# Moving-average products of self attention per head on 32 partitions, with a block-diagonal state, in place of padded queries

## The diff under test

The near products are made per head: the 32 partitions of a head in `ka` and `qa` are multiplied directly, four tiles of 128 into one bank per head, two heads alternating in two banks. The mask works on a head's 512 columns. The state is kept in a block-diagonal tile `state` that is zeroed once and into whose diagonal blocks ScalarE copies the four heads; one product on 128 partitions then adds the state of four heads. The padding on GpSimd and its tile are gone; the scale of the scores moves into `ka`. The moving-average products start one place later in TensorE's order, and `qa` is made later on VectorE.

```diff
-        qa_heads = a.sb("qa_heads", [P, GROUP, SEQ])
         ka_rows = a.sb("ka_rows", [P, TT - 1, P])
-        near = a.sb("near", [P, 2, GROUP, P])
+        state = a.sb("state", [P, TT - 1, P])
+        near = a.sb("near", [P, GROUP, SEQ])
...
+            return (["k"] * k_ahead + ["ka"] * ma + ["k2"] * k_ahead + ["y", "near0", "near1", "far", "near2", "near3"] * ma
+                    + fill + ["q"] * q_ahead)
...
+                pool.memset(state[:, :, :], 0.0).then_inc(s["state_set"], 1)
...
-                        pool.tensor_tensor(ka_rows[:, j, :], ka_rows[:, j, :], ka_rows[:, j - 1, :], ALU.add).then_inc(s["far_added"], 1)
-                def pad_qa(b, g):
-                    t = GROUPS * b + g
-                    pool.wait_ge(s["qa_made"], t + 1)
-                    at_least(pool, s["ma_done"], TT * t)
-                    for h in range(GROUP):
-                        pool.tensor_tensor(qa_heads[:, h, :], qa[:, g % QA_RING, :], head_rows[:, h:h + 1].to_broadcast([P, SEQ]), ALU.mult)\
-                            .then_inc(s["pad_made"], 1)
...
-                        pad_qa(b, g)
...
-                def near_products(b, c, j, at):
-                    place = use(*at, f"near{j}")
-                    if j == 0:
-                        pe.wait_ge(s["pad_made"], GROUP * (GROUPS * b + c + 1))
-                    cols = slice(j * P, (j + 1) * P)
-                    full(pe.matmul(bank(place).rearrange("p (h q) -> p h q", h=GROUP), ka[:, c % KA_RING, cols], qa_heads[:, :, cols],
-                                   start=True, stop=True), place)
+                def near_products(b, c, heads, at):
+                    places = [use(*at, f"near{h}") for h in heads]
+                    if heads[0] == 0:
+                        pe.wait_ge(s["qa_made"], GROUPS * b + c + 1)
+                    outs = [bank(place) for place in places]
+                    for j in range(TT):
+                        cols = slice(j * P, (j + 1) * P)
+                        for h, out in zip(heads, outs):
+                            fr = slice(h * HEAD, (h + 1) * HEAD)
+                            mm = pe.matmul(out[:, cols], ka[fr, c % KA_RING, cols], qa[fr, c % QA_RING, cols], start=True, stop=True)
+                            if j == TT - 1:
+                                full(mm, places[heads.index(h)])
...
-                    taken(pe, use(*at, f"near{j}"))
                     if j == 0:
+                        for h in range(GROUP):
+                            taken(pe, use(*at, f"near{h}"))
                         scored = BATCH * GROUPS if isinstance(at[0], int) and at[0] == BATCH else t + 2
                         pe.wait_ge(s["exp_made"], NS * scored)
                     if j == 1:
                         pe.wait_ge(s["far_added"], 2 * (t + 1))
+                    cols = slice(j * P, (j + 1) * P)
                     for h in range(GROUP):
-                        mm = pe.matmul(p_key[h * HEAD:(h + 1) * HEAD, 1, j * P:(j + 1) * P], e[:, j, c * P + h * HEAD:c * P + (h + 1) * HEAD],
-                                       near[:, j % 2, h, :], start=True, stop=(j == 0))
+                        mm = pe.matmul(p_key[h * HEAD:(h + 1) * HEAD, 1, cols], e[:, j, c * P + h * HEAD:c * P + (h + 1) * HEAD],
+                                       near[:, h, cols], start=True, stop=(j == 0), skip_group_check=True)
                     if j > 0:
-                        for h in range(GROUP):
-                            mm = pe.matmul(p_key[h * HEAD:(h + 1) * HEAD, 1, j * P:(j + 1) * P], ka_rows[:, j - 1, h * HEAD:(h + 1) * HEAD],
-                                           qa_heads[:, h, j * P:(j + 1) * P], start=False, stop=True)
+                        mm = pe.matmul(p_key[:, 1, cols], state[:, j - 1, :], qa[:, c % QA_RING, cols], start=False, stop=True,
+                                       skip_group_check=True)
                     mm.then_inc(s["ma_done"], 1)
...
-                        near_of(0)
+                        near_of(0, 1)
                         q_next(1)
                         if some:
                             far_products(*prev, at)
...
                         key_scores(b, g, 8)
                         key_scores(b, g, 9)
                         q_next(2)
-                        near_of(1)
+                        near_of(2, 3)
                         key_scores(b, g, 10)
                         key_scores(b, g, 11)
                         q_next(3)
                         values(b, g, 2)
                         q_next(4)
-                        ma(0)
-                        near_of(2)
                         q_next(5)
                         fill(0)
                         values(b, g, 3)
                         q_next(6)
-                        ma(1)
-                        near_of(3)
+                        ma(0)
                         q_next(7)
                         fill(1)
-                        ma(2)
+                        ma(1)
                         q_next(8)
                         fill(2)
+                        ma(2)
                         q_next(9)
                         fill(3)
                         ma(3)
...
+                    act.activation(ka[:, c % KA_RING, :], ka[:, c % KA_RING, :], ACT.Copy, scale=0.5 * ATT_SCALE, bias=0.5 * ATT_SCALE)\
+                        .then_inc(s["ka_made"], 1)
...
-                    act.activation(ka_rows[:, :, :], p_work[:, place[0], 0:(TT - 1) * P].rearrange("p (j d) -> p j d", j=TT - 1), ACT.Copy)\
-                        .then_inc(work_read[place[0]], 1)
+                    blocks = p_work[:, place[0], 0:(TT - 1) * P].rearrange("p (j d) -> p j d", j=TT - 1)
+                    for h in range(GROUP):
+                        fr = slice(h * HEAD, (h + 1) * HEAD)
+                        kept = act.activation(state[fr, :, fr], blocks[fr, :, fr], ACT.Copy)
+                    kept.then_inc(work_read[place[0]], 1)
...
-                        dve.wait_ge(s["pad_made"], GROUP * (t - 1))
+                        dve.wait_ge(s["ma_done"], TT * (t - 1))
...
-                def mask_near(b, c, j, at):
-                    place = use(*at, f"near{j}")
+                def mask_near(b, c, h, at):
+                    place = use(*at, f"near{h}")
                     filled(dve, place)
-                    mask = strict[:, :].rearrange("p (o q) -> p o q", o=1).to_broadcast([P, GROUP, P])
-                    dve.tensor_tensor(near[:, j % 2, :, :], p_work[:, place[0], :].rearrange("p (h q) -> p h q", h=GROUP), mask, ALU.mult)\
-                        .then_inc(work_read[place[0]], 1)
+                    if h == 0:
+                        at_least(dve, s["ma_done"], TT * (GROUPS * b + c))
+                    mask = strict[:, :].rearrange("p (o q) -> p o q", o=1).to_broadcast([P, TT, P])
+                    dve.tensor_tensor(near[:, h, :].rearrange("p (j q) -> p j q", j=TT), p_work[:, place[0], :].rearrange("p (j q) -> p j q", j=TT),
+                                      mask, ALU.mult).then_inc(work_read[place[0]], 1)
...
-                            make_qa(*next_)
                         maxima(0)
-                        mask(0)
+                        mask(0, 1)
...
-                        mask(1)
+                        mask(2, 3)
...
+                            make_qa(*next_)
                         maxima(10, 11)
```

More of the change, by code:

```diff
@@ L124, in self_attention @@
         ones = a.sb("ones", [P, HEAD])
-        head_rows = a.sb("head_rows", [P, GROUP])
         half = a.sb("half", [P, TT])
@@ L137, in self_attention @@
         p_work = a.ps("p_work", [P, 2, SEQ])
-        names = ("const_made masks_made heads_set ones_set w_turned w_hi w_lo b_loaded b_scaled rows_loaded shifted "
+        names = ("const_made masks_made state_set ones_set w_turned w_hi w_lo b_loaded b_scaled rows_loaded shifted "
                  "ln_stats ln_aggr ln_veps ln_rstd ln_done v_kept proj_hi xh_made q_hi q_twice k_hi k_twice ka_made q_lo k_lo "
-                 "qa_made pad_made key_scores query_scores exp_made tri_made max_made max_turned max_kept pv_done recip_made "
+                 "qa_made key_scores query_scores exp_made tri_made max_made max_turned max_kept pv_done recip_made "
                  "y_made far_added res_loaded res_stored ma_done z_made zh_made zl_made res_ready").split()
@@ L150, in self_attention @@
         ks_raw = ks[:, :, :, :].bitcast(F32)
-        staged = [v[:, :, :], e[:, :, :], qa_heads[:, :, :], res[:, :, :]]
+        staged = [v[:, :, :], e[:, :, :], near[:, :, :], res[:, :, :]]
         w_src = [w_attn[0:DIM, :], w_attn[DIM:2 * DIM, :], w_k2, w_proj]
@@ L178, in slot_uses @@
             fill = PROJ_TURNS if (b, g) == (0, 0) else OUTS if g == 1 and b > 0 else X_TURNS if g == 2 and b < BATCH - 1 else []
-            return (["k"] * k_ahead + ["ka"] * ma + ["k2"] * k_ahead + ["y", "near0", "far", "near1", "near2"] * ma
```

(45 more changed lines are left out.)

## What the kernel has to compute

```python
y_ar = jnp.einsum('bhqk,bhkd->bhqd', jax.nn.softmax(scores, axis=-1), v)
e = v[:, :, 1:, :] - y_ar[:, :, :-1, :]
q2 = q[:, :, 1:, :]
k2 = _heads(x[:, :-1] @ w_k2.T + b_k2)
qa = -jax.nn.leaky_relu(-q2 * scale, negative_slope=0.02)
ka = jax.nn.sigmoid(k2 * scale * 0.02)
ma = jnp.einsum('bhqd,bhkd->bhqk', qa, ka)
ma = jnp.where(jnp.tril(jnp.ones((t - 1, t - 1), dtype=bool)), ma, 0.0)
y_ma = jnp.einsum('bhqk,bhkd->bhqd', ma, e)
```

## The kernel as it stood

| | before |
|---|---|
| time, median of 3 (lowest to highest) | 2932.92 us (2927.77 to 2938.28) |
| the profiled execution: its time, its span | 2932.39 us, 2930.3 us |
| TensorE matmul busy, share of the span | 2669.9 us (91%) |
| VectorE / ScalarE / GpSimd busy | 1871.6 / 1226.3 / 452.9 us |
| GpSimd, padding of the queries (L356) | 139.4 us, 128 instructions |
| 0 to 1015 us: TensorE / VectorE / ScalarE / GpSimd busy | 930.31 / 706.00 / 445.60 / 281.16 us |

### One profiled run, no edit

How to read it: one execution, slowest core, us unless ns; L and a number is a source line. 1 busy time by engine, 2 the same in 40 slices (tenths; PEclk the granted TensorE clock), 3 DMA queues, 4 the chain that set the end, 5 groups by cost and what they waited for, 6 DMA issues and landing times. The chain is left out here.

```text
span 2930.3 us, 42954 instructions
## 1 busy us (share of the span) xinstructions
PE 2669.9 (91%) x15280; PEld 1704.4 (58%) x15280; DVE 1871.6 (64%) x2685; ACT 1226.3 (42%) x2120; POOL 452.9 (15%) x592
## 2 busy tenths in 40 slices
PE   7999899999999998588989899998989689999999
PEld 5656565656565655444545455444545268888887
DVE  6776676676767665566877787777777363333332
ACT  4453444444444443345555554555555232222221
POOL 1232323232323233101010100001010000000000
PEclk9999999999999999799999999999999899999999
DMA  3121111111111111311112111111110130000000
GB/s 119 30 51 41 48 43 46 44 45 44 45 44 45 44 30 37 119 44 37 48 51 73 43 47 47 47 47 47 43 51 17 71 133 29 29 32 30 32 33 19
DMA packets 62726, 140.93 MB, mean 48 GB/s; under 512 B 9352, under 2 KB 10376, under 8 KB 57480
## 3 DMA queue, kind: packets, MB, share of 16 engines
q1 hardware_dynamic: 62592, 138.97, 16.0%
HBM read 71.05 MB, written 25.17 MB: 33 GB/s over the span
## 5 line engine op out<-in xcount | busy, mean ns | idle before, releaser
L1803 DVE TENSOR_REDUCE xa_negmax<-xa_p_query 128x1 f32<-128x512 f32 x512 | 343.0, 687 | 180.8 <-PE xa_p_query L1463 175.1
L1648 ACT ACTIVATE xa_prob<-xa_p_key,xa_m_scale 128x512 f32<-128x512 f32 x512 | 335.6, 686 | 187.8 <-PE xa_p_key L1449 182.3
L902 DVE TENSOR_REDUCE sa_negmax<-sa_p_query 128x1 f32<-128x384 f32 (+3 forms) x384 | 227.6, 597 | 196.8 <-PE sa_p_query L491 194.8
L1449 PE MATMUL xa_p_key<-xa_qs,xa_ks 98*128 98x512 f32 x512 | 208.5, 438 | 51.0 <-ACT xa_prob L1648 48.5
L1463 PE MATMUL xa_p_query<-xa_ks,xa_qs 97*128 97x512 f32 x512 | 228.2, 450 | 28.3 <-DVE xa_negmax L1803 25.6
L490 PE MATMUL sa_p_query<-sa_ks,sa_qs 96*128 96x256 f32 (+2 forms) x512 | 216.8, 455 | 8.6 <-DMA sa_ks<-sa_ks 3.2
L1463 PEld LDWEIGHTS xa_p_query<-xa_ks,xa_qs 97*128 97x128 f32 x512 | 97.0, 191 | 187.9 <-DVE xa_negmax L1803 144.5
L2233 DVE SCALAR_TENSOR_TENSOR ff_h<-ff_pu,ff_silu 128x512 f32<-128x512 f32 x96 | 66.4, 692 | 210.0 <-ACT ff_silu L2155 209.7
L356 POOL TENSOR_TENSOR sa_qa_heads<-sa_qa,sa_head_rows 128x512 f32<-128x512 f32 x128 | 139.4, 1120 | 307.0 <-PE sa_p_key L562 307.0
L1449 PEld LDWEIGHTS xa_p_key<-xa_qs,xa_ks 98*128 98x128 f32 x512 | 96.3, 194 | 154.9 <-ACT xa_prob L1648 128.4
L2155 ACT ACTIVATE ff_silu<-ff_pg 128x512 f32<-128x512 f32 x96 | 57.3, 597 | 293.6 <-PE ff_pu L2105 293.6
(11 more groups left out here) (227 smaller groups left out, 5946.6 us busy)
## 6 DMA issues: line engine op xcount, KB each, us to landing
sa_rows<-in_x SPq DMA_DIRECT2D x8, 1024.0 KB, 6.8
sa_qs<-sa_qs SPq DMA_DIRECT2D x32, 256.0 KB, 2.9
sa_ks<-sa_ks SPq DMA_DIRECT2D x32, 256.0 KB, 2.9
sa_res<-in_x SPq DMA_DIRECT2D x8, 1024.0 KB, 5.4
x<-sa_res SPq DMA_DIRECT2D x32, 256.0 KB, 3.3
xa_rows<-x SPq DMA_DIRECT2D x8, 1024.0 KB, 5.6
xa_v_next<-in_ctx SPq DMA_DIRECT2D x8, 1024.0 KB, 5.4
xa_qs<-xa_qs SPq DMA_DIRECT2D x32, 256.0 KB, 2.9
```

What stands on the lines that cost most here:

```text
L902: dve.tensor_reduce(dst, src, AX_X, ALU.max, negate=True).then_inc(s["max_made"], 1)
L1449: pe.matmul(p_key[:, n % 2, :], ks[0:ROWS, slot, h, kt * P:(kt + 1) * P], qs[0:ROWS, slot, h, :], start=True, stop=True).then_inc(s["key_s ...
L1648: act.activation(prob[:, n % P_RING, :], p_key[:, n % 2, :], ACT.Exp, scale=m_scale[:, 0:1]).then_inc(s["exp_made"], 1)
L1803: dve.tensor_reduce(negmax[:, h, qt:qt + 1], p_query[:, n % 2, :], AX_X, ALU.max, negate=True)\
```

## Expected

The prediction took TensorE to bound the self attention stage. Per slot it summed -1.4 us (near products), -0.2 (state products) and +0.3 (far products' wait), times 31: -40 us, so 2893 us, range 2875 to 2945.

## Measured

The kernel needs nearly the same time, 0.38% less.

| | before | after |
|---|---|---|
| time, median of 9 (lowest to highest) | 2933.48 us (2927.77 to 2942.52) | 2920.51 us (2915.07 to 2934.57) |
| ratio, 95% interval | | 0.9962 (0.9945 to 0.9979) |
| TensorE matmul busy | 2669.9 us | 2657.8 us |
| GpSimd busy | 452.9 us | 303.4 us |
| 29 whole slots, from one copy of the turned maxima to the 29th after it | 1030.7 us (78.53 to 1109.26) | 1015.2 us (82.58 to 1097.78) |

The change makes the kernel 13 us faster. That lies in the stated range (2875 to 2945 us), on the forecast side, but it is a third of the forecast 40 us. The profiled execution of the changed kernel took 2929.05 us, only 3 us less than that of before (2932.39 us), though its 29 slots took 15.5 us less. The first of these slots starts 4.1 us later (82.58 against 78.53 us), after a granted clock of 0.84 instead of 0.93 in the first 75 us.

A forecast was written before the change was run, and what follows sets the result against it.

The forecast's parts named there:

- TensorE sets the pace: Self attention stage: TensorE busy 930 of 1015 us, so the change is priced by TensorE time per slot, times 31 or 32.
- Near products: 3.6 us before, 2.15 us after: Near products of a slot: 16 products of 128 columns on 32 partitions, in concurrent pairs, would save 1.4 us.
- State products save 0.2 us: State products of a slot: three of full height at 0.27 us instead of three fours at 0.33 us.
- The far products lose 0.3 us to the mask of the first head: Far products of a slot: they reuse the first near product's bank and wait for its mask, 0.3 us lost.
- Moving VectorE's work is off the path: VectorE in self attention: moving its work was claimed to be off the path, with no term in the sum.
- Every group that does a moving average gains alike: Moving averages in self attention: the same sum per slot was applied to all, times 31.
- Removing the padding from GpSimd is off the path: GpSimd in self attention: removing the padding was claimed to be off the path, with no term in the sum.
- The rival: Near products: pairs' weight loads stay serial, 130 ns each; slot 0.6 to 0.7 us longer, kernel near 2952 us; slower 0.23.

## Review

### Why the prediction was right in direction and wrong in size

The main cause of the 13 us gained: the near products of two heads, on different 32 partitions, run partly at once. With the two heads' products in turn instead of in pairs, and everything else of the change in place, the kernel took 2942.95 us in one execution, no less than before (2933.72 in the same comparison); 29 slots of self attention took 1032.7 us, against 1015.2 us in pairs and 1030.7 us before the change; and a pair took 1.63 instead of 1.09 us. The main cause why it is 13 and not 40 us: the near products saved 1.0 us of a slot instead of 1.4, the new state product saved nothing, the far products' wait took back 0.4 us of each slot, a wait for VectorE took back 0.7 us more of every fourth, and the last group, behind the loop, became 4 us longer.

- *TensorE sets the pace, so TensorE time per slot, times 31, is the price.* Right where TensorE does not wait for others: in a slot of the fourth group, which has neither transposes nor the output projection, 1.0 us less of near products and 0.4 us more of waiting would make -0.6 us, and the slot shown went from 32.07 to 31.41 us. It failed in the third group and in the last, below. The stage was also taken for shorter than it is: its 32 copies of the maxima run to 1139 us, not to 1015, and a slot takes 35.5 us on average (1030.7 us for 29), not 31.
- *Near products: 3.6 us before, 2.15 us after.* This term was mis-sized at both ends, and it is the step that cost most. Taken between the mask records around them, less the scores that stand there anyway, the four old products cost 0.85 us each, 3.4 us in all. The new ones take 2.18 us, close to the forecast, by two errors that cancelled: one product on 32 partitions takes 0.20 us in turn where 0.27 was assumed, and pairing gives a factor of 1.5 where 2 was assumed. But about 0.1 us is lost ahead of each pair and 0.1 us behind the first, so 2.45 us. The Trainium skill, page "TensorE: Matmul & The Clock Gate", section "Measured speedup vs the span model", gives a measured speedup of 3.07 for four row tiles with 512 columns, so less than the number of tiles there too. The trace agrees in kind, with 1.5 for two.
- *State products save 0.2 us.* Failed. The full product takes 0.25 instead of 0.34 us, but the step from the products on 32 columns each to the full form takes 0.35 instead of 0.24 us. With the state product put back to four products by columns the third group's slot took 34.50 us against 34.51: nothing either way. The Trainium skill, page "TensorEngine Tiling (Array Packing)", section "Key Properties", says that changing the tiling mode drains TensorE. The trace fits that, with about 0.1 us more at each change between full form and tiles that it shows (0.16 against 0.07, 0.23 against 0.13 and 0.35 against 0.24 us); no run parts the change of mode from other causes.
- *The far products lose 0.3 us to the mask of the first head.* Right in kind; it is 0.4 us (their first record comes 0.47 us after the record ahead of it, 0.07 us before the change). With the far products moved behind the next value products only 0.15 us of the slot came back, because the following pair needs the same bank and then waited for ScalarE's copy.
- *Moving VectorE's work is off the path.* Failed in one slot of four. All near products of the slot and the far products' wait now stand ahead of the scores whose maximum VectorE takes before it normalises the next element's rows, so the rows are ready 23.4 us into the slot instead of 22.3, while TensorE, with a moving-average and a near product gone from ahead of the transposes, is ready for them as early as before; it waited 1.02 us, seven times. From record to record the wait costs 1.18 us, and 0.46 us comes back at the slot's end, where TensorE waits for VectorE's last work on these rows (0.37 us instead of 0.83). So the slot should go by -0.6 + 1.18 - 0.46, which is +0.1 us, and it went from 34.37 to 34.51 us. With the normalisation moved into an idle stretch of VectorE that slot fell from 34.51 to 33.29 us, and with the far products moved as well the kernel took 2905.52 us, 0.9898 of before (0.9871 to 0.9926).
- *Every group that does a moving average gains alike, some 31 of them.* Failed in the last one. Behind the loop no scores stand between the products, so TensorE waits in full for VectorE's masks, ScalarE's state copy and `e`: 4.4 us against 0.2 us before. From the last copy of the maxima to the output projection it takes 44.3 instead of 40.2 us, and 44.5 to 45.7 us in every other run with products per head. No run tried another order there.
- *Removing the padding from GpSimd is off the path.* Right as far as the traces show: GpSimd's busy time fell by 149.5 us, of which the padding was 139.4, and before the change the list of TensorE's waits in self attention has none for the padded queries. Its 28 waits for GpSimd's work on the exponentials fell from 21.6 to 19.3 us in all. The padding was not put back by itself.
- *The rival: weight loads stay serial at 130 ns and the kernel gets slower.* It did not happen: the records of the near products follow one another every 68 ns in pairs, and every 102 ns even with the heads in turn. The 130 ns were the busy time of the far products' loads divided by their number, not the length of one load, which is recorded with 198 ns.

What stays open: the slots of an element's first group ran at a lowered granted clock (0.90 to 0.95) in 5 of 7 cases after the change and in 3 of 7 before, one profile each. In the four other runs with the heads in pairs it was 1 or 2 of 7, and with the heads in turn 4 of 7. So the profile of the changed kernel is the extreme, and nothing shown ties these cases to the pairs. They move single times, though: these seven slots took 230.6 us in the changed kernel's profile and 221.6 us with only the far products moved, more than that edit brought.

### What to carry to other kernels

Price products that are to run side by side in the array with the time that such a pair takes together, and add about 0.1 us for each change of form around them; two half-used products are not one. Before moving work in an engine's order, list what it now stands ahead of and what was hidden behind it: here a pair of products put earlier made another engine's work late, 1.02 us of waiting, and giving that work an idle stretch further ahead won the time back. Look at the last turn of a loop by itself: what the other products hid in the turns before, TensorE waited for there in full, 4.4 us. Where two results are now filled together, look at who needs the first one's bank next.

### What the runs showed of the hardware

Weight loads of the near products, from 100 to 1060 us (busy us, mean ns, idle before), in pairs and then in turn:

```profile
L530 PEld LDWEIGHTS sa_p_work<-sa_qa,sa_ka 32*128 32x128 f32 x880 | 53.6, 187 | 3.6
```

```profile
L530 PEld LDWEIGHTS sa_p_work<-sa_qa,sa_ka 32*128 32x128 f32 x871 | 82.7, 186 | 3.7
```

One load is recorded with 186 or 187 ns in both, and with 198 ns for the full-height weights of the far products, so loads overlap one another in all three. The busy time divided by their number is 61 ns in pairs, 95 ns in turn and 130 ns at full height. That is close to the spacing of the products' records (68, 102 and 135 ns), and it does not tell whether the load or the product sets the pace. By the starts of the records, a float32 product of 128 columns on 32 partitions costs 0.20 us by itself and 0.14 us in a pair, against 0.27 us at full height.
